# Layernorm statistics moved from GpSimd to ScalarE and VectorE, with other buffering of the first stage and other load order in the preparation

**Trace summary.** The page is one execution under the profiler, slowest core; times in us unless marked ns, Lnnn a source line. Parts: engine busy times, 40 slices in busy tenths (PEclk is TensorE's granted clock), DMA queues, the critical chain, the costliest instruction groups (busy, mean ns, idle before and its releaser), DMA issues.

```text
span 7958.9 us, 64811 instructions; the slowest of 8 cores (7947.7 to 7958.9 us)
## 1 busy us (share of the span) xinstructions
PE 4388.6 (55%) x19904; PEld 1964.5 (25%) x20288; DVE 1559.3 (20%) x2296; ACT 2319.2 (29%) x3522; POOL 1582.6 (20%) x1958
## 2 busy tenths in 40 slices
PE   3666666632222222222226799799889975555555
PEld 1222222210000000000013344344434432222222
DVE  1211212111111111111110122133223212222221
ACT  0333333302222222222223233233323322222222
POOL 2222222234444444444430000000000000000000
PEclk8888888865555655655568999999999987777777
DMA  4111111131112111111103011122112201111110
GB/s 123 72 66 72 69 69 69 66 112 68 63 61 68 60 64 53 48 48 47 54 27 82 20 55 54 35 73 90 64 48 93 87 32 44 40 44 40 44 40 29
DMA packets 183209, 475.80 MB, mean 60 GB/s; under 512 B 51149, under 2 KB 51278, under 8 KB 182868
## 3 DMA queue, kind: packets, MB, share of 16 engines
q1 hardware_dynamic: 98740, 295.19, 12.1%
q10 hardware_dynamic: 84128, 176.45, 5.7%
HBM read 295.12 MB, written 176.42 MB: 59 GB/s over the span
## 4 chain that ended last, share of the span: by engine, by line
PE 45%; POOL 19%; ACT 15%; DVE 9%; issue 7%; DMA 3%; ACTq 1%; POOLq 1%; DVEq 0%; SPq 0%
PE PC L989 12%; PE PA L898 6%; PE PB L898 6%; PE PB L697 4%; PE PA L420 4%; PE PA L844 3%; PE PB L861 3%; ACT L209 2%; DVE st L192 2%; PE PT L187 2%; PE PC L1038 2%; POOL p2F L666 2%; POOL p2g L640 2%; POOL p2F L675 2%; POOL p2D L657 2%
## 5 line engine op out<-in xcount | busy, mean ns | idle before, releaser
L989 PE MATMUL PC<-v_res,pt_sb 128*128 128x512 bf16 x3971 | 968.8, 404 | 301.4 <-ACT pt_sb L976 291.2
L197 POOL TENSOR_TENSOR st<-st,s_cst 128x1 f32<-128x1 f32 x224 | 42.9, 191 | 3512.4 <-DVE st L192 3499.5
L187 PE MATMUL PT<-s_id,xn2b 128*128 128x128 bf16 x512 | 64.8, 307 | 1096.4 <-ACT xn2b L213 1096.4
L989 PEld LDWEIGHTS PC<-v_res,pt_sb 128*128 128x128 bf16 x4096 | 414.8, 103 | 811.4 <-issue 408.8
L898 PE MATMUL PA<-kT_res,qT_t 128*128 128x512 bf16 x2045 | 484.9, 392 | 40.1 <-ACT P_bf L933 23.1
L898 PE MATMUL PB<-kT_res,qT_t 128*128 128x512 bf16 x1999 | 460.3, 379 | 2.6
L209 ACT ACT_TABLE_LOAD x154 | 197.6, 1283 | 814.9 <-DVE st L207 814.9
L697 PE MATMUL PB<-W_eff,xn2T 128*128 128x512 bf16 x992 | 326.8, 501 | 100.1 <-ACT xn2T L690 99.7
L420 PE MATMUL PA<-W_dd,xnT 128*128 128x512 bf16 x995 | 336.6, 507 | 4.5 <-issue 3.8
L187 PEld LDWEIGHTS PT<-s_id,xn2b 128*128 128x128 bf16 x512 | 49.6, 139 | 1151.8 <-issue 1151.8
L450 POOL TENSOR_TENSOR g_bf<-delta_f,s_B1bc 128x1024 bf16<-128x1024 f32 x64 | 150.3, 2348 | 816.2 <-ACT delta_f L442 816.2
(11 more groups left out here) (167 smaller groups left out, 6780.8 us busy)
## 6 DMA issues: line engine op xcount, KB each, us to landing
sc_z<-zs ACTq DMA_DIRECT2D x96, 512.0 KB, 5.1
zl<-sc_z SPq DMA_DIRECT2D x96, 512.0 KB, 5.0
xb<-x SPq DMA_DIRECT2D x64, 512.0 KB, 3.7
sc_delta<-delta_f ACTq DMA_DIRECT2D x64, 512.0 KB, 2.6
sc_res<-res_f ACTq DMA_DIRECT2D x64, 512.0 KB, 2.6
p2A<-x SPq DMA_DIRECT2D x64, 512.0 KB, 3.9
p2B<-sc_delta SPq DMA_DIRECT2D x64, 512.0 KB, 5.8
p2C<-sc_res SPq DMA_DIRECT2D x64, 512.0 KB, 6.6
```

Source lines behind the costliest of these rows:

```text
L187: e.transpose(o, i_, s_id[:, :]),
L989: mpv = sch.add("tensor", lambda e, jj=j, nn=n, pp=p: e.matmul(PC[:, nn * 512:(nn + 1) * 512], pt_sb[pp][:, jj, :], v_res[:, jj * 1024 + n ...
```

**Timings so far.**

| | before |
|---|---|
| time, median of 2 runs | 8047.95 us (7966.18 and 8129.72) |
| time of the profiled execution | 7960.59 us |
| its span, slowest core | 7958.9 us |
| mean granted TensorE clock | 0.77 of full |
| busy in the span: TensorE matmul, VectorE, ScalarE, GpSimd | 55%, 20%, 29%, 20% |
| chain that ended last: TensorE, GpSimd, ScalarE, VectorE | 45%, 19%, 15%, 9% |

**Computes.**

```python
x = x + attn_a(layernorm(x))     # projections, softplus, sums along the sequence
x = x + ffn(layernorm(x))        # one 1024x1024 weight plus a low-rank part
x = x + attn_b(layernorm(x))     # full softmax attention, 8192 keys
x = x + ffn(layernorm(x))

def layernorm(x, eps=1e-5):
    m = jnp.mean(x, axis=-1, keepdims=True)
    v = jnp.var(x, axis=-1, keepdims=True)
    return (x - m) / jnp.sqrt(v + eps)

def attn_a(x):
    delta, Bs, Cs, residual = jnp.split(x @ W_proj.T, 4, axis=-1)
    delta = softplus(delta @ W_delta.T + b_delta)
    dA = jnp.exp(delta * A1) * B1
    dB = jnp.cumsum(delta * B1, axis=1)
    uC = jnp.sum(x * Cs, axis=1, keepdims=True)
    Csum = jnp.sum(Cs, axis=1, keepdims=True)
    return dA * uC + dB * Csum + residual * D
```

**Patch.** The statistics of the layernorm, five small GpSimd operations on 128 x 1 and a sixth behind the square root, become ScalarE activations and VectorE operations; the constants s_cst go. In the first stage x has three buffers for two and its loads are issued in another order, and cs_bf has one buffer for two. In the preparation of q, k and v the next tile's load may be issued across the borders of a group of four tiles, by a list of the tiles to come.

```diff
@@ -158,7 +158,6 @@
     s_wtmp = [R(es_wtmp, nc.sbuf_tensor(f"s_wtmp{p}", [128, 1024], F32, side="right"))
               for p in range(2)]
     s_sqscr = C(nc.sbuf_tensor("s_sqscr", [128, 1024], BF16))
-    s_cst = C(nc.sbuf_tensor("s_cst", [128, 4], F32))
     s_out = [C(nc.sbuf_tensor("s_out0", [128, 1024], F32))] * 2
 
     PA = C(nc.psum_tensor("PA", [128, 1024], F32))
@@ -194,25 +193,25 @@
         msq = sch.add("scalar", lambda e: e.activation(s_sqscr[:, :], xin[:, :], AF.Square,
                                                        accum_out=stats[:, 1:2]), w_x,
                       inc=("s", 1))
-        sch.add("gpsimd", lambda e: e.tensor_mul(stats[:, 2:3], stats[:, 0:1], s_cst[:, 0:1]),
-                (VM(mv),), inc=("g", 1))
-        sch.add("gpsimd", lambda e: e.tensor_mul(stats[:, 3:4], stats[:, 1:2], s_cst[:, 1:2]),
-                (SM(msq),), inc=("g", 1))
-        sch.add("gpsimd", lambda e: e.tensor_mul(stats[:, 4:5], stats[:, 2:3], stats[:, 2:3]),
-                inc=("g", 1))
-        sch.add("gpsimd", lambda e: e.tensor_sub(stats[:, 5:6], stats[:, 3:4], stats[:, 4:5]),
-                inc=("g", 1))
-        mg6 = sch.add("gpsimd", lambda e: e.tensor_add(stats[:, 6:7], stats[:, 5:6],
-                                                       s_cst[:, 2:3]), inc=("g", 1))
+        mng = sch.add("scalar", lambda e: e.activation(stats[:, 2:3], stats[:, 0:1], AF.Identity,
+                                                       scale=-1.0 / 1024.0), (VM(mv),), inc=("s", 1))
+        mvh = sch.add("scalar", lambda e: e.activation(stats[:, 3:4], stats[:, 1:2], AF.Identity,
+                                                       scale=1.0 / 1024.0), (SM(msq),), inc=("s", 1))
+        ms = sch.add("scalar", lambda e: e.activation(stats[:, 4:5], stats[:, 2:3], AF.Square),
+                     (SM(mng),), inc=("s", 1))
+        mv2 = sch.add("vector", lambda e: e.tensor_sub(stats[:, 5:6], stats[:, 3:4],
+                                                       stats[:, 4:5]), (SM(ms), SM(mvh)), inc=("v", 1))
+        ms2 = sch.add("scalar", lambda e: e.activation(stats[:, 6:7], stats[:, 5:6], AF.Copy,
+                                                       bias=EPS), (VM(mv2),), inc=("s", 1))
         mv3 = sch.add("vector", lambda e: e.reciprocal(stats[:, 7:8], stats[:, 6:7]),
-                      (GM(mg6),), inc=("v", 1))
+                      (SM(ms2),), inc=("v", 1))
         ms3 = sch.add("scalar", lambda e: e.activation(stats[:, 8:9], stats[:, 7:8], AF.Sqrt),
                       (VM(mv3),), inc=("s", 1))
-        mg9 = sch.add("gpsimd", lambda e: e.tensor_mul(stats[:, 9:10], stats[:, 2:3],
-                                                       stats[:, 8:9]), (SM(ms3),), inc=("g", 1))
+        mv4 = sch.add("vector", lambda e: e.tensor_mul(stats[:, 9:10], stats[:, 2:3],
+                                                       stats[:, 8:9]), (SM(ms3),), inc=("v", 1))
         mxn = sch.add("scalar", lambda e: e.activation(xn_bf[:, :], xin[:, :], AF.Identity,
                                                        bias=stats[:, 9:10], scale=stats[:, 8:9]),
-                      (GM(mg9),), inc=("s", 1))
+                      (VM(mv4), SM(ms3)), inc=("s", 1))
         return mxn
 
     wtmp_prev = {0: None, 1: None}
@@ -280,9 +279,6 @@
         wtmp_prev[0] = GM(mg4)
         mz1 = sch.add("gpsimd", lambda e: e.memzero(s_t1[:, :]), inc=("g", 1))
         mz2 = sch.add("gpsimd", lambda e: e.memzero(s_t2[:, :]), inc=("g", 1))
-        sch.add("gpsimd", lambda e: e.memset(s_cst[:, 0:1], -1.0 / 1024.0), inc=("g", 1))
-        sch.add("gpsimd", lambda e: e.memset(s_cst[:, 1:2], 1.0 / 1024.0), inc=("g", 1))
-        sch.add("gpsimd", lambda e: e.memset(s_cst[:, 2:3], EPS), inc=("g", 1))
         _ck(2)
 
         mwp0 = load_weight(Wp0, wp0_d)
@@ -380,13 +376,13 @@
 
         if phases >= 1:
             Cp = es_p1t.enter_context
-            xb = [Cp(nc.sbuf_tensor(f"xb{p}", [128, 1024], F32)) for p in range(2)]
+            xb = [Cp(nc.sbuf_tensor(f"xb{p}", [128, 1024], F32)) for p in range(3)]
             xn_bf = [Cp(nc.sbuf_tensor(f"xn_bf{p}", [128, 1024], BF16)) for p in range(3)]
             xnT = [Cp(nc.sbuf_tensor(f"xnT{p}", [128, 8, 128], BF16)) for p in range(3)]
             delta_f = [Cp(nc.sbuf_tensor(f"delta_f{p}", [128, 1024], F32)) for p in range(2)]
             e1_f = [Cp(nc.sbuf_tensor("e1_f0", [128, 1024], F32))] * 2
             res_f = [Cp(nc.sbuf_tensor(f"res_f{p}", [128, 1024], F32)) for p in range(2)]
-            cs_bf = [Cp(nc.sbuf_tensor(f"cs_bf{p}", [128, 1024], BF16)) for p in range(2)]
+            cs_bf = [Cp(nc.sbuf_tensor("cs_bf0", [128, 1024], BF16))] * 2
             g0_bf = [Cp(nc.sbuf_tensor("g0_bf0", [128, 1024], BF16))] * 2
             m_bf = [Cp(nc.sbuf_tensor("m_bf0", [128, 1024], BF16))] * 2
             st1 = [Cp(nc.sbuf_tensor(f"st1_{p}", [128, 16], F32)) for p in range(3)]
@@ -395,9 +391,9 @@
             mk = {}
 
             def p1A(i):
-                p = i % 2
+                p = i % 3
                 q3 = i % 3
-                PTt = PT1 if p == 0 else PT2
+                PTt = PT1 if i % 2 == 0 else PT2
                 w_x = [LD(mk[("lx", i)]), SM(mk.get(("xn_c", i - 3))),
                        GM(mk.get(("m", i - 3))), TM(mk.get(("tp", i - 3)))]
                 if i == 0:
@@ -445,7 +441,8 @@
                 mk[("sp", i)] = mln
                 mk[("dst", i)] = dma("scalar", sc_delta[i, :, :], delta_f[p][:, :], ch=f"sdl{p}")
                 mcb = sch.add("scalar", lambda e, pp=p: e.copy(cs_bf[pp][:, :], PB[:, :]),
-                              (TM(mcs), GM(mk.get(("m", i - 2), 0))), inc=("s", 1))
+                              (TM(mcs), GM(mk.get(("m", i - 1), 0)),
+                               TM(mk.get(("colsum", i - 1), 0))), inc=("s", 1))
                 mk[("csbf", i)] = mcb
                 mg0 = sch.add("gpsimd", lambda e, pp=p: e.tensor_mul(
                     g0_bf[pp][:, :], delta_f[pp][:, :], s_B1bc[:, :]),
@@ -489,20 +486,19 @@
                         (), inc=("t", 1) if n == 1 else None)
                 mk[("colsum", i)] = mcl
 
-            for i in range(2):
-                mk[("lx", i)] = dma("sync", xb[i][:, :], x_d[i * 128:(i + 1) * 128, :],
-                                    ch=f"lxb{i % 2}")
-            p1A(0)
-            p1A(1)
-            mk[("lx", 2)] = dma("sync", xb[0][:, :], x_d[2 * 128:3 * 128, :],
-                                (SM(mk[("xn_c", 0)]),), ch="lxb0")
-            p1A(2)
+            for i in range(5):
+                if i < NT:
+                    mk[("lx", i)] = dma("sync", xb[i % 3][:, :], x_d[i * 128:(i + 1) * 128, :],
+                                        (SM(mk.get(("xn_c", i - 3))),), ch=f"lxb{i % 3}")
+                if i < 3:
+                    p1A(i)
             for i in range(NT):
                 p1B(i)
+                if i + 5 < NT:
+                    mk[("lx", i + 5)] = dma("sync", xb[(i + 5) % 3][:, :],
+                                            x_d[(i + 5) * 128:(i + 6) * 128, :],
+                                            (SM(mk[("xn_c", i + 2)]),), ch=f"lxb{(i + 5) % 3}")
                 if i + 3 < NT:
-                    mk[("lx", i + 3)] = dma("sync", xb[(i + 3) % 2][:, :],
-                                            x_d[(i + 3) * 128:(i + 4) * 128, :],
-                                            (SM(mk[("xn_c", i + 1)]),), ch=f"lxb{(i + 3) % 2}")
                     p1A(i + 3)
 
             sch.barrier()
@@ -766,13 +762,13 @@
             def prep_group(tiles, pg):
                 last = None
                 tiles = list(tiles)
+                seq = mk3.get("prepseq", {})
                 for j, ti in enumerate(tiles):
                     tc = mk3["tcnt"]
                     tl = tc % 4
-                    if ("gld", tc) not in mk3:
-                        prep_load(ti, tc)
-                    if j + 1 < len(tiles) and ("gld", tc + 1) not in mk3:
-                        prep_load(tiles[j + 1], tc + 1)
+                    for tq in (tc, tc + 1):
+                        if ("gld", tq) not in mk3 and tq in seq:
+                            prep_load(seq[tq], tq)
                     PTp = PT2 if tc % 2 == 0 else PT1
                     mtp = transposes8(PTp, xq_in[tc % 2],
                                       (LD(mk3[("gld", tc)]), SM(mk3.get(("gev", tc - 2), 0))))
@@ -783,8 +779,11 @@
                                    (TM(mtp),), inc=("s", 1))
                     mk3[("gev", tc)] = last
                     mk3["tcnt"] = tc + 1
+                    if ("gld", tc + 2) not in mk3 and (tc + 2) in seq:
+                        prep_load(seq[tc + 2], tc + 2)
                 return last
 
+            mk3["prepseq"] = {j: j for j in range(32)}
             for g in range(8):
                 pg = g % 2
                 mev = prep_group(range(4 * g, 4 * g + 4), pg)
@@ -834,6 +833,7 @@
 
             for r in range(KR):
```

(1 more changed line is left out.)

**Estimate beforehand.** The prediction took stage two to be bound by one chain through in-order GpSimd; 365 us there, 43 in stage one and the last round and about 0 from buffers made about 410 off 7960: 7560 us, range 7480 to 7720.

**After the run.** Faster: a run takes 3.1% less time than it did.

The changed kernel took 7829.06 us (median of 13 runs, 7716.99 to 7875.04), the kernel before 8100.74 us (median of 10, 7965.83 to 8252.90). The ratio is 0.9688, 95% interval 0.9604 to 0.9771: 3.1% faster, some 250 us, where about 410 us (some 5%) were forecast.

A forecast was written before the change was run, and what follows sets the result against it.

The forecast's parts named there:

- the new buffers: Third x buffer, single cs_bf and earlier loads of the preparation: they move no wait that ends last, about 0 us.
- The main cause: Stage two, 64 tiles: in-order GpSimd no longer held by small layernorm operations, 5.7 us a tile, 365 us.
- The first gap: Stage two, from p2H's end to GpSimd's first product of the next tile: shrinks from 4.3 to about 0.2 us.
- so that costs nothing: Stage two: ScalarE must normalize before the tile's Exp, which ends about when GpSimd's second product does; cost nothing.
- The second norm: Stage two: VectorE no longer waits for x1, so sum to normalization takes about 3.6 us for 5.2.
- The last round: Last attention round, 32 tiles: shorter small chain saves about 0.45 us a tile; 43 us together with stage one.
- Stage one: First stage, 64 tiles: shorter small chain saves about 0.45 us a tile; 43 us together with the last round.
- The counter-case: ScalarE-VectorE hand-overs, some six in two norms a tile, cost 0.5 us more: time near 7970 us; within 2%, chance 0.05.

**Why the prediction was wrong.**

The prediction forecast 7560 us from 7960, a gain of about 410 us: 365 in stage two (5.7 us in each of 64 tiles), 43 in stage one and the last round together, and 0 from the new buffers (its sum gives 7550; it was set 10 us above). Measured were 3.1%, some 250 us: 208 in stage two, 37 in stage one and 0 in the last round. Between the two undisturbed cores that were compared the difference is 258 us, but the 13 us of it outside these stages lie within the spread between cores. The fastest runs, from 7716.99 us, are just inside the forecast's 7480 to 7720 us; that is owed to the width of the range and not to its sum.

**The main cause was named rightly.** The kernel became faster since GpSimd's large products in stage two no longer stand in its queue behind the small operations of the layernorm. With only GpSimd's two waits put back, and the statistics left on ScalarE and VectorE, stage two took 2334.7 us; the kernel before took 2335.1 and the changed kernel 2126.9. With the buffers and load order alone it took 2336.1 us. The chain of a tile became 3.57 us shorter by the change; 0.91 us of that, from the shorter small operations themselves, stayed when the waits were put back, and none of it reached the tile (37.55 us as before), since TensorE's product took 0.91 us more. What the release is worth without the shorter operations wasn't measured.

**The first gap.** It was to shrink by 4.1 us a tile, and did by 4.04 (6.65 to 2.61 us from p2H to GpSimd's first product).

**The step that failed: "so that costs nothing".** The prediction said that ScalarE would finish the third norm's normalization before the tile's Exp at no cost. In fact the stretch from GpSimd's first product to the one that reads the Exp grew by 2.02 us a tile, from 7.40 to 9.42. Two things make it up:

- 1.29 us: VectorE's small product of two tensors in SBUF, 128 x 1, was held until GpSimd's running product ended (1.52 us where it takes 0.16 elsewhere). With the same product in the form of a tensor times a scalar per row it took 0.21 us and the stretch 8.13 us. The Trainium skill, "SBUF — State Buffer", section "Who interferes with whom", says that a VectorE instruction with two SBUF inputs contends with a GpSimd instruction that reads SBUF, and that the order of issue decides which of the two waits. The traces agree: two tensors took up to 1.53 us and ended within 0.02 us of GpSimd's product, while the reciprocal, with one input, took 0.16 us inside the same product. It is easily missed in planning, as in the kernel before no VectorE operation with two SBUF tensors started while a GpSimd product ran, and it was the release of GpSimd that put one there.
- 0.73 us (8.13 less 7.40): the issue of stores. In ScalarE's list the table load of the Exp (1.28 us) stands behind the normalization and the issue of its store. In the kernel before the store was long issued, and the table load began 0.08 us after GpSimd's second product ended. With the hold gone the normalization ends 0.06 us after that product, together with it, as forecast, but then the store's issue (0.33 us) comes first, and in the first 32 tiles that of a second store. The table load begins 0.80 us after the product in the mean (0.55 us with one store, 1.05 with two). The forecast left these issues out. The table load itself lies between product and Exp in both kernels and is no part of the loss.

**The second norm.** From the sum for the second norm to its normalization 1.6 us were to go, as its small operations no longer wait behind GpSimd's addition of x1: the stretch from the Exp's product to the second normalization fell by 1.55 us.

**The product was counted as a constant.** It is not one: it grew from 6.67 to 6.83 us with the change, and the rest of the miss in stage two is that and rounding (4.04 - 2.02 + 1.55 - 0.16 = 3.41 us a tile for 5.7). Small here, this is large elsewhere. With GpSimd held the chain was 0.91 us shorter than before the change, the product 0.91 us longer, and the tile the same. With the held operation freed the chain lost 1.29 us and the product gained 0.70. The granted clock shows why: half clock (1.2 GHz) lasted for 3.68 us of the product before the change, 4.01 us after it, 5.50 us where GpSimd was held and 5.40 us with the held operation freed, in the mean of 58 tiles, and the product grew by half of each difference, by 0.16, 0.91 and 0.86 us over the kernel before. With the held operation freed the product took the whole saving in the first 32 tiles (34.14 and 34.13 us a tile) and almost nothing of it in the rest (34.11 and 33.00). With TensorE kept busy by added products, and the hold gone, tiles that were granted the full clock did the 16 matmuls in 3.61 us for 4.96, and the tile took 31.71 us for 33.61. The Trainium skill, "TensorE: Matmul & The Clock Gate", gives start-to-start times of matmuls of 512 columns as 426.7 ns at the low clock and 215.7 ns at the high one (section "Wait — 56ns, not 53.3ns?"). The traces agree: 0.43 us between weights in a stretch granted 0.50, and 0.215 to 0.216 us between the starts of the 16 matmuls in one granted 1.00.

**The last round: 14 us forecast, 0 measured.** The norm's chain got shorter as forecast (from VectorE's writing of x3b to the normalization 6.66 to 6.28 us, in the mean of 30 tiles), and both products behind it got longer: from the normalization to the end of the feed-forward product 9.42 to 9.60 us, from the copies to the end of the attention product 11.28 to 11.44. The tile is 44.01 us before and 44.02 after. The granted clock again accounts for most of it: half clock lasts 8.09 us for 7.69 in the first of the two stretches and 6.06 for 5.88 in the second, and half of that is 0.29 of the 0.34 us. No experiment was made in this round, so this is read from the traces of the two kernels alone.

**Stage one: 29 us forecast, 37 measured.** Means over 55 tiles: the chain from the g product to the normalization fell from 10.03 to 9.65 us, the sequence behind it to the next delta from 7.79 to 7.56, the tile from 22.83 to 22.22. Here TensorE's product in that sequence came out shorter: half clock lasts 5.37 us of that sequence for 5.76, and half of the difference is 0.20 us. The 37 us are not as firm as those of stage two. In the kernel with GpSimd held, whose stage one is that of the changed kernel, it took 1381.6 to 1422.0 us by core, at granted clocks from 0.84 down to 0.76; before, all eight cores took 1417.8 to 1418.9 us.

**The counter-case** had each hand-over between ScalarE and VectorE 0.5 us dearer than counted. They cost about 0.1 us each: ScalarE's idle time across the reciprocal is 0.36 us, of which the reciprocal is 0.16 and the rest two hand-overs.

**What to carry to other kernels.**

When an in-order engine is released, list what will now run at the same time as its long operations: here a VectorE operation with two SBUF tensors, 128 x 1, waited for the rest of GpSimd's operation (1.52 us), while the form with a scalar per row (0.21 us) or ScalarE's (0.29 us) didn't wait. List too what stands behind the delayed work in the other engine's order, down to the issue of a store (0.33 us). Small operations that wait on others are best kept off the engine that carries the long ones; that was worth 208 of some 250 us here. Where TensorE idles between bursts, a shorter chain isn't a shorter tile: read the burst's time at both granted clocks, and count a saving of about a microsecond as uncertain until the tile itself has been measured: 1.29 us less in the chain gave 0.01 us in one half of the stage and 1.11 us in the other.

**What the runs showed of the hardware.**

- A tile's time can stay the same to 0.01 us (37.55) though its chain changed by 0.91 us, as TensorE's burst made up the whole difference; the last round did so as well (44.01 and 44.02).
- Over five kernels the product of 16 matmuls grew by half of the time for which its granted clock stood longer at 0.50 (3.68 to 5.50 us of half clock, 6.67 to 7.58 us for the product).
- 60 added products that ended 2.5 us ahead of the transposes did not keep the clock up (it fell 2.46 us after the last of them, 0.50 in the burst, tile 34.12 us); with the chain 1.3 us shorter, some tiles were granted 1.00 and others not.
- A VectorE product of 128 x 1 was recorded with 0.16 to 1.53 us by what GpSimd did; ScalarE's form of it with 0.29 us and VectorE's with a scalar per row with 0.21 us, in every one of 224 calls.
